# Gates of the gated experts made for two sequences at a time, the first sequence scaled by ScalarE alone, and one block diagonal bias product for each pair

## The chip, the cores and the metric

The kernel runs on the 8 cores of one Trainium2 chip. The cores do not talk to each other: each holds 4 of the 32 sequences and runs the same program on them. The metric is the device time of the slowest core, in microseconds.

## What is computed

The program is a chain of eight sub-layers on a stream x of 32 sequences with 128 tokens of 128 numbers; each one adds its result to x, and reads x through a layer norm. The sixth of them, a mixture of eight gated experts, is the one that the change touches:

```python
def _layernorm(x, axis=-1, eps=1e-05):
    m = jnp.mean(x, axis=axis, keepdims=True)
    v = jnp.var(x, axis=axis, keepdims=True)
    return (x - m) / jnp.sqrt(v + eps)
...
    def _L2_ffn_ref(x, gate_w, gate_b, expert_w, expert_b):
        B, S, D, O, E, K = (4, 256, 128, 128, 8, 2)
        logits = jnp.einsum('bsd,ed->bse', x, gate_w) + gate_b
        if K < E:
            topv, topi = jax.lax.top_k(logits, K)
            keep = jax.nn.one_hot(topi, E, dtype=jnp.float32).sum(axis=-2)
            logits = jnp.where(keep > 0, logits, -jnp.inf)
        gate_score = jax.nn.softmax(logits, axis=-1)
        expert_out = jnp.einsum('bsd,edo->bseo', x, expert_w) + expert_b
        out = jnp.einsum('bseo,bse->bso', expert_out, gate_score)
        return out
...
    x = x + _L2_ffn_ref(_layernorm(x, axis=-1), L2_ffn_gate_w, L2_ffn_gate_b, L2_ffn_expert_w, L2_ffn_expert_b)
    x = x + _L3_xattn_ref(_layernorm(x, axis=-1), ctx_1024, ctx_1024, mask_BxSxS2_fk0)
```

For each token, eight logits are made; the two largest are kept and turned into gates by a softmax; all eight experts are applied to the token, and their results are summed with the gates as weights (six of which are zero). The experts' biases are summed with the same weights.

## The kernel before

A core keeps its four sequences (numbered j = 0 to 3, tokens on the partitions) in SBUF in the tile `chip.x`, in two pairs: pair 0 is sequences 0 and 1, pair 1 sequences 2 and 3. Each sub-layer is a class with one method per engine. The order of the instructions on each engine is written out by hand, and the engines wait for each other by semaphores that only count up; on one engine an instruction that reads what an earlier one wrote waits by a semaphore too. Between two sub-layers VectorE measures each pair (`statistics`, L239 on: `bn_stats`, `bn_aggr`, the variance plus epsilon), GpSimd takes the power -1/2 (L258), VectorE writes the normalised tokens (`normalise`, L266), and TensorE turns them (`turn`, L275), with filling products on an idle tile ahead (`keep_clock`, L229).

`GatedFFN` (from L2020) is the sixth sub-layer.

- TensorE (`tensor`): `route(g)` (L2093) makes the logits of one pair, two products of 8 columns into bank 6. `products(at)` (L2105) makes one piece of the list `PIECES`: the four experts from `first` on for sequence `j`, one product of 512 columns into one of six PSUM banks; the last sequence's first half is cut in two. An f32 product stands in the trace as two records, so a piece is "x2". `turn_gates` (L2112) transposes the gates of the four sequences, `biases(j)` (L2119) multiplies each with the eight biases, and `add_up` (L2132) adds tiles of scaled experts to those sums by products with the identity.
- VectorE (`vector`): the gates are made in ten steps for all four sequences at once (L2191 to L2213): logits plus bias, the eight largest (`max`), logits less the largest (`shifted`), places of the two largest (`max_index`), `match`, `is_kept`, `kept`, their sum, its reciprocal, the gates. Then `take(j, e)` (L2221) adds expert e of sequence j, times its gate, to x. `VECTOR_ORDER` gives the order: experts 0 to 3 of every sequence, with sequences 0 and 1 in turns; a `take` waits for the one before it on the same sequence. Between the last four, of sequence 3, stand the steps of pair 0's statistics. Two adds join what the other engines made of pair 0: the merge (L2232) and the biases (L2235). At the end `chip.add` (L301) updates pair 1.
- ScalarE (`scalar`): copies the turned tokens (`xnT`, L2168), makes the exponential of the shifted logits (L2171), scales experts 4 to 7 of each sequence by their gates into `mixed` (L2162), and copies the transposed gates (`gateT`, L2177).
- GpSimd (`gpsimd`): adds the four scaled tiles of sequences 0, 1 and 2 (L2264, L2268), three adds for each.

The order in which TensorE goes through all this:

```python
        for at in range(1, 4):
            products(at)
        turn_gates()
        products(4)
        products(5)
        for j in range(SEQS):
            biases(j)
        for at in (6, 7, 8):
            products(at)
        add_up(2, self.HALF, self.HALF + 1)
        add_up(3, self.HALF, GATED)
```

Of the kernel before, what the change touches and what calls it, by code (L numbers as in the profile page):

```python
# [28 lines left out]
PAIR = 2  # L29
# [108 lines left out]
def places(arrays):  # L138

    found, at = {}, 0  # L140
    for name, rows, shape in arrays:
# [21 lines left out]
              ("w_expert", 128, (GATED * DIM,)), ("b_expert", GATED, (DIM,))],  # L163
# [1856 lines left out]
class GatedFFN(Phase):  # L2020
# [10 lines left out]
    ROUTE, OUT = TURN[0], TURN[1]  # L2031
# [4 lines left out]
    PIECES = [(0, 4, 4), (0, 0, 4), (1, 4, 4), (1, 0, 4), (2, 4, 4), (2, 0, 4),  # L2036
              (3, 4, 4), (3, 0, 2), (3, 2, 2)]
    SPLIT = {(0, 4): 1, (0, 0): 0, (1, 4): 3, (1, 0): 2, (2, 4): 5, (2, 0): 4,
             (3, 4): 1, (3, 0): 0, (3, 2): 2}

    def __init__(self, chip, p):
# [12 lines left out]
        self.gateT = sb("gated_gateT", [E, COLS])  # L2054
        self.mixed = chip.wide[0][:, 0:SEQS, :].rearrange("p b (e d) -> p b e d", d=DIM)
# [7 lines left out]
    def place(self, j, e):  # L2063

        first = max(at for (b, at) in self.SPLIT if b == j and at <= e)
        return self.chip.bank[:, self.SPLIT[j, first], (e - first) * DIM:(e - first + 1) * DIM]

    def y_made(self, j, e):

        for done, (b, first, size) in enumerate(self.PIECES):  # L2070
            if b == j and first <= e < first + size:
                return done + 1
# [7 lines left out]
    def sum_of(self, j):  # L2080

        if j < PAIR:
            return self.chip.bank[:, self.OUT, seq(j)]
        return self.chip.bank[:, TURN[j - PAIR], seq(PAIR)]

    def tensor(self, pe):
# [3 lines left out]
        def route(g):  # L2090
            pe.wait_ge(chip.xnT_ready, nth(self.p - 1, g))
            for j in range(SEQS)[seqs(g)]:
                last = nc.tensor.matmul(bank[:, self.ROUTE, j * E:(j + 1) * E], chip.xnT[:, seq(j)],  # L2093
                                        w["w_gate"], start=True, stop=True)
            last.then_inc(self.routed, 1)

        def products(at):
            j, first, size = self.PIECES[at]
            if at == 6:
                pe.wait_ge(self.by_scalar, self.HALF)  # L2100
            elif at == 7:
                pe.wait_ge(self.by_vector, self.vector_done(0, 3))
            elif at == 8:
                pe.wait_ge(self.by_vector, self.vector_done(1, 3))
            nc.tensor.matmul(bank[:, self.SPLIT[j, first], 0:size * DIM], chip.xnT[:, seq(j)],  # L2105
                             w["w_expert"][:, first * DIM:(first + size) * DIM],
                             start=True, stop=True).then_inc(self.y_ready, 1)

        def turn_gates():
            pe.wait_ge(self.step_done, self.STEPS)  # L2110
            for j in range(SEQS):
                last = nc.tensor.transpose(bank[0:E, self.ROUTE, seq(j)], self.gate[:, j, :],  # L2112
                                           chip.ident[:, :])
            last.then_inc(self.gates_turned, 1)

        def biases(j):
            if j == 0:
                pe.wait_ge(self.gateT_ready, 1)
            last = nc.tensor.matmul(self.sum_of(j), self.gateT[:, seq(j)], w["b_expert"], start=True,  # L2119
                                    stop=(j < PAIR))  # L2120
            if j == SEQS - 1:
                last.then_inc(self.mixed_up, 1)

        def add_up(j, first, last):
            if j == 3:
                pe.wait_ge(chip.updated, nth(self.p, 0))
# [639 lines left out]
```

## Time and profile before

| | us |
|---|---|
| three timed runs | 214.4, 214.71, 230.82 |
| their median | 214.71 |
| the profiled execution, its own time | 215.05 |
| its span, slowest core (core 5) | 212.2 |
| spans of the eight cores | 210.8 to 212.2 |
| TensorE products busy | 197.7 (93%) |
| VectorE busy | 145.4 (69%) |
| ScalarE busy | 110.7 (52%) |
| GpSimd busy | 48.5 (23%) |

The span runs from the first to the last instruction of the slowest core; the execution's own time has the start and the end of the program around it. Times in the rows below count from the span's start, on core 5. A busy time is a sum over stages: in the gated experts' 14 us, from about 179 to 193 us, the engines take turns, and a busy TensorE may be running filling products.

### The profile page before, as it was taken

Reading aid. Unit: us, or ns where it says so; the run is one execution under the profiler, and the core shown is the slowest. Engines: PE = TensorE matmul, PEld = TensorE weight load, DVE = VectorE, ACT = ScalarE, POOL = GpSimd, SP = SyncE. Lnnn points to the kernel's source line nnn. Section 1 sums busy time; section 2 is a strip of 40 time slices with the busy share of each in tenths; the row PEclk is TensorE's granted clock in tenths of the full one; section 3 lists DMA queues with packets and bytes.
Section 4 is the critical chain, followed back from the end, with each engine's and each line's share of the span. In section 5 each row is a group of like instructions: output and inputs, shape, how many; then the busy total and the mean of one; then the engine's idle time right before and its main releaser. Section 6 shows DMA issues by size and latency. Waiting matters only on the chain.

```text
span 212.1 us, 3655 instructions; the slowest of 8 cores (210.8 to 212.2 us)
## 1 busy us (share of the span) xinstructions
PE 197.7 (93%) x1205; PEld 157.2 (74%) x1205; DVE 145.4 (69%) x515; ACT 110.7 (52%) x291; POOL 48.5 (23%) x89
## 2 busy tenths in 40 slices
PE   8969999889999989999997999999999998999993
PEld 5648989768887867889975756877878786467773
DVE  5468668377679689877587965376556867687733
ACT  2545666755353665645577642466656650271331
POOL 5293540110001021752110001211203014372010
PEclk9979999999999999999999999999999999999999
DMA  5999600000000000000000000000000000000001
GB/s 96 288 313 333 237 3 2 3 0 0 3 0 0 2 0 3 2 2 0 3 0 2 3 0 0 0 0 3 0 3 0 3 0 0 0 0 5 0 0 49
DMA packets 3066, 7.19 MB, mean 34 GB/s; under 512 B 283, under 2 KB 2075, under 8 KB 2664
## 3 DMA queue, kind: packets, MB, share of 16 engines
q1 hardware_dynamic: 3048, 6.97, 10.8%
q8 instruction: 9, 0.15, 0.3%
q14 instruction: 9, 0.07, 0.1%
HBM read 6.71 MB, written 0.26 MB: 33 GB/s over the span
## 4 chain that ended last, share of the span: by engine, by line
PE 69%; DVE 20%; issue 4%; ACT 4%; POOL 1%; POOLq 0%; DVEq 0%
PE bank L780 9%; PE bank L643 7%; PE bank L1011 5%; PE bank L1030 5%; PE bank L766 5%; PE bank L229 5%; PE bank L1387 4%; ACT slots_powers L1857 2%; PE bank L275 2%; PE bank L1357 2%; DVE xn L266 2%; PE bank L2105 2%; PE bank L1720 2%; PE bank L1021 1%; DVE ln_stats L243 1%
## 5 line engine op out<-in xcount | busy, mean ns | idle before, releaser
L258 POOL TENSOR_TENSOR ln_rstd<-ln_shifted_var,minus_half 128x2 f32<-128x2 f32 x16 | 11.3, 704 | 86.0 <-DVE ln_shifted_var L252 84.3
L229 PE MATMUL bank<-idle 128*128 128x256 bf16 x187 | 26.1, 291 | 1.0 <-POOL rms_eps L373 1.0
L780 PE MATMUL bank<-x_v,head_powersT 128*128 128x36 f32 x192 | 24.7, 270 | 0.0
L780 PEld LDWEIGHTS bank<-x_v,head_powersT 128*128 128x128 f32 x192 | 24.0, 191 | 1.0 <-issue 0.3
L229 PEld LDWEIGHTS bank<-idle 128*128 128x128 bf16 x187 | 19.4, 105 | 5.2 <-POOL rms_eps L373 1.0
L852 ACT COPY head_powersT<-bank 128x384 f32<-128x384 f32 x32 | 15.1, 479 | 13.1 <-PE bank L766 12.8
L1082 ACT ACTIVATE wide<-bank,w_tree_in 128x256 f32<-128x256 f32 (+1 forms) x32 | 13.5, 470 | 14.2 <-DVE tree_decide L1116 14.1
L643 PE MATMUL bank<-x_own_kT,head_qT 128*128 128x308 f32 x64 | 20.3, 441 | 0.1
L766 PE MATMUL bank<-w_first,head_powers 128*128 128x128 f32 x96 | 16.0, 281 | 1.6 <-issue 1.3
L1011 PE MATMUL bank<-xnT,w_tree_in 128*128 128x256 f32 (+1 forms) x64 | 17.1, 383 | 0.3 <-ACT wide L1082 0.3
L1030 PE MATMUL bank<-wide,w_tree_out 128*128 128x256 f32 (+1 forms) x64 | 16.5, 379 | 0.0
L766 PEld LDWEIGHTS bank<-w_first,head_powers 128*128 128x128 f32 x96 | 12.0, 151 | 4.3 <-issue 2.1
L1127 DVE SCALAR_TENSOR_TENSOR wide<-bank,w_tree_in,wide 128x256 f32<-128x256 f32 (+1 forms) x32 | 14.0, 479 | 1.1 <-PE bank L1021 0.5
L1116 DVE TENSOR_SCALAR tree_decide<-bank,w_tree_in 128x256 bf16<-128x256 f32 x16 | 7.7, 482 | 9.0 <-PE bank L1011 9.0
L643 PEld LDWEIGHTS bank<-x_own_kT,head_qT 128*128 128x128 f32 x64 | 11.3, 195 | 3.0 <-issue 0.6
L266 DVE TENSOR_SCALAR xn<-x_stream,ln_mean_var,ln_rstd 128x128 f32<-128x128 f32 x32 | 10.4, 366 | 4.2 <-POOL ln_rstd L258 4.2
L1011 PEld LDWEIGHTS bank<-xnT,w_tree_in 128*128 128x128 f32 (+1 forms) x64 | 11.4, 189 | 2.4 <-ACT wide L1082 1.1
L844 ACT ACTIVATE head_powers<-head_below 128x616 f32<-128x616 f32 x16 | 11.6, 727 | 2.2 <-DVE head_below L674 1.9
L1030 PEld LDWEIGHTS bank<-wide,w_tree_out 128*128 128x128 f32 (+1 forms) x64 | 10.9, 190 | 1.0
L275 PE MATMUL bank<-w_first,xn 128*128 128x128 f32 x32 | 6.7, 292 | 4.2 <-DVE xn L266 4.2
L1387 PE MATMUL bank<-wide,w_moe 128*128 128x256 f32 x36 | 9.8, 394 | 0.3 <-DVE wide L1513 0.3
L1357 PE MATMUL bank<-xnT,w_moe 128*128 128x256 f32 x36 | 9.9, 392 | 0.0
(263 smaller groups left out, 407.3 us busy)
## 6 DMA issues: line engine op xcount, KB each, us to landing
w_moe<-in_moe SPq DMA_DIRECT2D x1, 1184.0 KB, 16.0
w_tree_in<-in_tree_in SPq DMA_DIRECT2D x1, 1029.0 KB, 10.7
w_tree_out<-in_tree_out SPq DMA_DIRECT2D x1, 1024.0 KB, 13.2
w_gated<-in_gated SPq DMA_DIRECT2D x1, 584.0 KB, 16.8
w_slots<-in_slots SPq DMA_DIRECT2D x1, 580.0 KB, 13.3
w_masks<-in_masks SPq DMA_DIRECT2D x1, 335.8 KB, 11.7
w_x<-in_x SPq DMA_DIRECT2D x1, 323.5 KB, 7.7
x_stream<-in_x SPq DMA_DIRECT2D x2, 128.0 KB, 4.3
```

The lines of the kernel that those rows point to most:

```text
L229: self.nc.tensor.matmul(self.bank[:, bank, cols(0)], self.idle[:, :], self.idle[:, 0:1].broadcast_to([128, PAIR * TOK]), start=True, stop= ...
L266: last = self.nc.vector.tensor_scalar(self.xn[:, j, :], self.x[:, j, :], self.mean_var[:, j, 0:1], self.rstd[:, j:j + 1], ALU.subtract, AL ...
L643: last = chip.nc.tensor.matmul(chip.bank[:, self.SCORES + quad, 0:QUAD * KEYS], buf.qT[:, quad, seq(j)], self.context.own_kT[:, j, :, :] . ...
L766: last = nc.tensor.transpose(bank[:, self.TURNED + g, c * TOK:(c + 1) * TOK], padded[:, at:at + 128], chip.ident[:, :])
L780: last = nc.tensor.matmul(bank[:, self.SUMS, self.WIDTH * part:self.WIDTH * (part + 1)], buf.powersT[:, part, c * TOK:(c + 1) * TOK], self ...
L852: nc.scalar.copy(buf.powersT[:, q % QUADS, :], bank[:, self.TURNED + g, 0:self.CHUNKS * TOK])\
L1011: nc.tensor.matmul(bank[0:m, self.IN + k % self.IN_BANKS, cols(0)], w_in[:, at:at + m], chip.xnT[:, cols(g)], start=True, stop=True)\
L1030: nc.tensor.matmul(bank[:, self.OUT[g], cols(0)], w_out[0:m, t, c, :], self.masked[0:m, k % self.BUFFERS, cols(g)], start=(k % self.PER == ...
L1082: nc.scalar.activation(self.act_of[0:m, k % self.BUFFERS, cols(g)], bank[0:m, self.IN + k % self.IN_BANKS, cols(0)], ACT.Silu, bias=b_in[0 ...
L1127: nc.vector.scalar_tensor_tensor(out=self.masked[0:m, k % self.BUFFERS, cols(g)], in0=bank[0:m, self.COUNT + c, cols(0)], scalar=target[0: ...
L1357: nc.tensor.matmul(bank[:, self.up_bank(m), cols(0)], w["w_up"][:, self.order[n], :], chip.xnT[:, cols(g)], start=True, stop=True).then_in ...
L1387: nc.tensor.matmul(bank[:, self.OUT[g], cols(0)], w["w_down"][:, k, :], self.units[:, k, cols(g)], start=(n == 0), stop=(n == self.C - 1))\
```

## The change

The gates are made for each pair by itself, pair 0 first: logits, ten steps, exponential, transposition, copy and bias product exist once for each pair. A pair's gates lie side by side in one [128 x 16] tile, so that one transposition and one bias product of 256 columns serve two sequences; for this the biases are stored as a block diagonal of 16 rows and 256 columns. ScalarE scales all eight experts of sequence 0, and VectorE takes experts 0 to 3 of sequences 1, 2 and 3, one sequence after the other. GpSimd adds the eight tiles of sequence 0, the four of sequence 1 and two pairs of sequence 2; TensorE adds the remaining two tiles of sequence 2 and four of sequence 3. The last sequence is made in two pieces, first half first. The statistics of pair 0 come behind the last `take`, in one run.

```diff
-              ("w_expert", 128, (GATED * DIM,)), ("b_expert", GATED, (DIM,))],
+              ("w_expert", 128, (GATED * DIM,)), ("b_expert", PAIR * GATED, (PAIR * DIM,))],
...
+    PIECES = [(0, 4), (0, 0), (1, 4), (1, 0), (2, 4), (2, 0), (3, 0), (3, 4)]
+    BANKS = {(0, 4): 1, (0, 0): 0, (1, 4): 3, (1, 0): 2, (2, 4): 5, (2, 0): 4, (3, 0): 1, (3, 4): 0}
+    SCALAR_ORDER = [(0, 4), (0, 5), (0, 6), (0, 7), (0, 0), (0, 1), (0, 2), (0, 3),
+                    (1, 4), (1, 5), (1, 6), (1, 7), (2, 4), (2, 5), (2, 6), (2, 7),
+                    (3, 4), (3, 5), (3, 6), (3, 7)]
...
-    VECTOR_ORDER = [(0, 0), (1, 0), (0, 1), (1, 1), (0, 2), (1, 2), (0, 3), (1, 3),
-                    (2, 0), (2, 1), (2, 2), (2, 3), (3, 0), (3, 1), (3, 2), (3, 3)]
+    VECTOR_ORDER = [(1, 0), (1, 1), (1, 2), (1, 3), (2, 0), (2, 1), (2, 2), (2, 3),
+                    (3, 0), (3, 1), (3, 2), (3, 3)]
...
+        def turn_gates(g):
+            pe.wait_ge(self.step_done, self.STEPS * (g + 1))
+            nc.tensor.transpose(bank[0:PAIR * E, TURN[g], 0:TOK],
+                                self.gate[:, seqs(g), :].rearrange("p b e -> p (b e)"),
+                                chip.ident[:, :]).then_inc(self.gates_turned, 1)
+
+        def biases(g):
+            pe.wait_ge(self.gateT_ready, g + 1)
+            nc.tensor.matmul(bank[:, TURN[g], cols(0)], self.gateT[:, g, :], w["b_expert"],
+                             start=True, stop=(g == 0)).then_inc(self.mixed_up, 1)
...
-        for at in range(1, 4):
-            products(at)
-        turn_gates()
+        products(1)
+        products(2)
+        turn_gates(0)
+        products(3)
+        biases(0)
         products(4)
+        turn_gates(1)
         products(5)
-        for j in range(SEQS):
-            biases(j)
-        for at in (6, 7, 8):
-            products(at)
-        add_up(2, self.HALF, self.HALF + 1)
-        add_up(3, self.HALF, GATED)
+        biases(1)
+        products(6)
+        products(7)
+        pe.wait_ge(self.halved, self.HALVED[2])
+        add_up(2, 4)
+        add_up(2, 6)
+        for e in (4, 5, 6, 7):
+            pe.wait_ge(self.by_scalar, self.scalar_done(3, e))
+            add_up(3, e, e == 7)
...
+        exps(0)
         act.wait_ge(self.step_done, self.STEPS)
...
+        for j, e in self.SCALAR_ORDER[0:3]:
+            scaled(j, e)
+        exps(1)
+        for j, e in self.SCALAR_ORDER[3:6]:
+            scaled(j, e)
+        take_gates(0)
+        for j, e in self.SCALAR_ORDER[6:8]:
+            scaled(j, e)
+        act.wait_ge(self.step_done, 2 * self.STEPS)
+        for j, e in self.SCALAR_ORDER[8:12]:
+            scaled(j, e)
+        take_gates(1)
+        for j, e in self.SCALAR_ORDER[12:]:
+            scaled(j, e)
...
+        chip.normalise(dve, self.p, 0)
+        chip.normalise(dve, self.p, 1)
+        w.wait(dve)
+        gates(0)
+        gates(1)
+        for j, e in self.VECTOR_ORDER:
             take(j, e)
...
+        chip.statistics(dve, p + 1, 0)
         dve.wait_ge(self.by_vector, self.vector_done(3, 3))
         dve.wait_ge(self.mixed_up, 3)
-        chip.add(dve, p, 1, bank[:, TURN[0]:TURN[1] + 1, seq(PAIR)])
+        chip.add(dve, p, 1, by_seq(bank[:, TURN[1], cols(0)]))
...
+        for a in (0, 2, 4, 6):
+            pool.wait_ge(self.by_scalar, a + 2)
+            halve(a, a + 1)
```

TensorE's instructions in the kernel before, from the second pair's logits to the last piece (L2105 are the pieces, L2112 the transposed gates, L2119 the biases):

```order
L2093 MATMUL bank<-w_gated,xnT 128x8 x2
L2105 MATMUL bank<-w_gated,xnT 128x512 x3
L2112 MATMUL bank<-w_first,gated_gate 8x128 x4
L2105 MATMUL bank<-w_gated,xnT 128x512 x2
L2119 MATMUL bank<-w_gated,gated_gateT 128x128 x4
L2105 MATMUL bank<-w_gated,xnT 128x512
L2105 MATMUL bank<-w_gated,xnT 128x256 x2
```

The same stretch of the changed kernel (L2111 the transposed gates of a pair, L2118 its biases):

```order
L2095 MATMUL bank<-w_gated,xnT 128x8 x2
L2105 MATMUL bank<-w_gated,xnT 128x512 x2
L2111 MATMUL bank<-w_first,gated_gate 16x128
L2105 MATMUL bank<-w_gated,xnT 128x512
L2118 MATMUL bank<-w_gated,gated_gateT 128x256
L2105 MATMUL bank<-w_gated,xnT 128x512
L2111 MATMUL bank<-w_first,gated_gate 16x128
L2105 MATMUL bank<-w_gated,xnT 128x512
L2118 MATMUL bank<-w_gated,gated_gateT 128x256
L2105 MATMUL bank<-w_gated,xnT 128x512 x2
```

The first transposition moved up by one piece, and the first bias product stands ahead of pieces 4 and 5, which are sequence 2, where all biases stood behind them.

VectorE's instructions in the kernel before, from the merge of pair 0 on (L2221 is a `take` of sequence 3, L2242 to L2250 are steps of pair 0's statistics):

```order
L2232 TENSOR_TENSOR x_stream<-x_stream,wide 128x256
L2235 TENSOR_TENSOR x_stream<-bank,x_stream 128x256
L2221 SCALAR_TENSOR_TENSOR x_stream<-bank,gated_gate,x_stream 128x128
L237 MEMSET carrier 128x1
L2242 BN_STATS ln_stats<-x_stream 128x6
L2221 SCALAR_TENSOR_TENSOR x_stream<-bank,gated_gate,x_stream 128x128
L237 MEMSET carrier 128x1
L2245 BN_STATS ln_stats<-x_stream 128x6
L2221 SCALAR_TENSOR_TENSOR x_stream<-bank,gated_gate,x_stream 128x128
L237 MEMSET carrier 128x1
L2249 BN_AGGR ln_mean_var<-ln_stats 128x2
L2250 BN_AGGR ln_mean_var<-ln_stats 128x2
```

The same stretch of the changed kernel, with the `take`s (L2235) that now stand ahead of it, up to the update of pair 1 (L301):

```order
L2235 SCALAR_TENSOR_TENSOR x_stream<-bank,gated_gate,x_stream 128x128 x12
L2250 TENSOR_TENSOR x_stream<-x_stream,wide 128x256
L2254 TENSOR_TENSOR x_stream<-bank,x_stream 128x256
L237 MEMSET carrier 128x1
L243 BN_STATS ln_stats<-x_stream 128x6 x2
L237 MEMSET carrier 128x1
L248 BN_AGGR ln_mean_var<-ln_stats 128x2 x2
L237 MEMSET carrier 128x1
L252 TENSOR_SCALAR ln_shifted_var<-ln_mean_var 128x2
L301 TENSOR_TENSOR x_stream<-bank,x_stream 128x256
```

All twelve `take`s moved ahead of the merge, and nothing stands between the steps of the statistics.

## Rows read from the trace of the kernel before

**Rows 1.** The chain that ended last, 179 to 190 us: start us, us, what.

```profile
179.77 0.14 issue
179.90 0.58 PE bank L2093 x4
...
180.76 0.86 PE bank L2105 x2
181.62 0.36 PE bank L2093 x4
...
182.07 0.20 DVE gated_logit L2191
...
182.30 0.39 DVE gated_top L2194 x4
...
182.90 0.57 DVE gated_top_at L2200 x4
...
184.66 0.20 DVE gated_gate L2213
...
184.91 0.60 PE bank L2112 x4
185.51 1.72 PE bank L2105 x4
```

**Rows 2.** VectorE's timeline, 184 to 192 us: start us, us, instruction, [idle before, released by].

```profile
184.89 2.16 DVE L2221 SCALAR_TENSOR_TENSOR x_stream<-bank,gated_gate,x_stream 128x128 f32<-128x128 f32 x8
187.26 1.71 DVE L2221 SCALAR_TENSOR_TENSOR x_stream<-bank,gated_gate,x_stream 128x128 f32<-128x128 f32 x4 [0.22 <-PE bank L2105]
188.89 0.41 DVE L2232 TENSOR_TENSOR x_stream<-x_stream,wide 128x256 f32<-128x256 f32 x1
189.34 0.42 DVE L2235 TENSOR_TENSOR x_stream<-bank,x_stream 128x256 f32<-128x256 f32 x1
...
191.76 0.42 DVE L301 TENSOR_TENSOR x_stream<-bank,x_stream 128x256 f32<-128x256 f32 x1
```

**Rows 3.** ScalarE's timeline, 184 to 189 us.

```profile
184.88 1.15 ACT L2162 ACTIVATE wide<-bank,gated_gate 128x128 f32<-128x128 f32 x4 [1.72 <-DVE gated_gate L2213]
185.90 0.56 ACT L2177 COPY gated_gateT<-bank 8x512 f32<-8x512 f32 x1
186.37 2.11 ACT L2162 ACTIVATE wide<-bank,gated_gate 128x128 f32<-128x128 f32 x8
```

**Rows 4.** VectorE's timeline at the end of the sub-layer before, both pairs' updates.

```profile
175.57 0.42 DVE L301 TENSOR_TENSOR x_stream<-bank,x_stream 128x256 f32<-128x256 f32 x1
...
176.91 0.42 DVE L301 TENSOR_TENSOR x_stream<-bank,x_stream 128x256 f32<-128x256 f32 x1
```

**Rows 5.** GpSimd beside VectorE: timelines; last, L2264's durations in ns, min/median/max.

```profile
173.84 0.42 POOL L2012 TENSOR_SCALAR wide<-wide 128x256 f32<-128x256 f32 x1 [0.46 <-ACT wide L1874]
...
173.91 0.61 DVE L1967 SCALAR_TENSOR_TENSOR slots_keep<-wide,slots_h 128x256 f32<-128x256 f32 x1
...
188.91 0.71 POOL L2264 TENSOR_TENSOR wide<-wide 128x128 f32<-128x128 f32 x1
...
L2264 POOL TENSOR_TENSOR wide<-wide x6: 452/454/708, 185.6 to 188.9; 128x128 f32<-128x128 f32 x6
```

**Rows 6.** TensorE's timeline behind the gated experts: filling products, then pair 0's turn.

```profile
191.43 2.16 PE L229 MATMUL bank<-idle 128*128 128x256 bf16 x18
193.76 0.44 PE L275 MATMUL bank<-w_first,xn 128*128 128x128 f32 x2 [0.17 <-DVE xn L266]
```

**Rows 7.** Two stretches: length, TensorE busy (records), granted clock, DMA.

```profile
78.00:81.00 3.00, 1.70 (x10) 1.00 0.00 0
10.00:15.00 5.00, 2.88 (x11) 0.79 0.97 314
```

**Rows 8.** The chain that ended last, TensorE's 14 pieces of the last sub-layer.

```profile
204.56 0.43 PE bank L2490 x2
...
208.52 0.46 PE bank L2508 x4
```

More of the change, by code:

```diff
@@ L2124, in add_up @@
-        def add_up(j, first, last):
-            if j == 3:
-                pe.wait_ge(chip.updated, nth(self.p, 0))
-            for e in range(first, last):
-                if j == 3:
-                    pe.wait_ge(self.by_scalar, self.HALF * j + e - self.HALF + 1)
-                else:
-                    pe.wait_ge(self.halved, 3 * j + 3)
-                done = nc.tensor.matmul(self.sum_of(j), chip.ident[:, :], self.mixed[:, j, e - self.HALF, :],
-                                        start=False, stop=(e == last - 1))
-            done.then_inc(self.mixed_up, 1)
+                pe.wait_ge(self.by_scalar, self.scalar_done(0, 3))
@@ L2185, in vector @@
         step = Steps(dve, self.step_done)
-        for g in PAIRS:
-            chip.normalise(dve, self.p, g)
-        w.wait(dve)
-        dve.wait_ge(self.routed, 2)
-        logit, kept, total = self.logit[:, :, :], self.kept[:, :, :], self.total[:, :]
-        step(nc.vector.tensor_tensor(out=logit, in0=bank[:, self.ROUTE, 0:SEQS * E].rearrange(
-            "p (b e) -> p b e", e=E), in1=bc(w["b_gate"], 1, SEQS), op=ALU.add))
-        for j in range(SEQS):
-            last = nc.vector.max(out=self.top[:, j, :], in_=self.logit[:, j, :])
@@ L2195, in vector @@
-        step(last)
-        step(nc.vector.tensor_tensor(out=self.shifted[:, :, :], in0=logit,
-                                     in1=bc(self.top[:, :, 0], 2, E), op=ALU.subtract), False)
-        assert step.count == self.SHIFTED
-        for j in range(SEQS):
-            last = nc.vector.max_index(self.top_at[:, j, :], self.top[:, j, :],
-                                       self.logit[:, j, :])
-        step(last)
-        step(nc.vector.tensor_tensor(
-            out=self.match[:, :, :, :], in0=bc(self.top_at[:, :, 0:TOP_GATED], 2, E),
-            in1=bc(bc(chip.w["moe"]["number"][:, 0:E], 1, SEQS), 3, TOP_GATED), op=ALU.is_equal))
@@ L2206, in vector @@
-        step(nc.vector.tensor_reduce(self.is_kept[:, :, :], self.match[:, :, :, :], AX.X, ALU.add))
-        dve.wait_ge(self.power_ready, 1)
-        step(nc.vector.tensor_tensor(out=kept, in0=self.is_kept[:, :, :], in1=self.power[:, :, :],
-                                     op=ALU.mult))
-        step(nc.vector.tensor_reduce(total, kept, AX.X, ALU.add))
-        step(nc.vector.reciprocal(total, total))
-        step(nc.vector.tensor_tensor(out=self.gate[:, :, :], in0=kept, in1=bc(total, 2, E),
-                                     op=ALU.mult))
```

183 lines of the change are left out of this document (95 added, 88 removed).

## The prediction

> **What bounds the kernel now.** I read the chain that ended last first, from 179 us to the step where the gated experts hand over to the next sub-layer, then VectorE's timeline beside it, then ScalarE's and GpSimd's. The chain [rows 1] runs through TensorE's four waits in turn: gating products, VectorE's making of the gates (from 182.07 to 184.66 + 0.20 = 184.86 us), then TensorE without a break: turning the gates, two expert pieces, the biases. VectorE's timeline [rows 2] has the second half: eight `take`s of sequences 0 and 1 in 2.16 us, a wait of 0.22 us for a piece of TensorE, four `take`s of sequence 2 in 1.71 us, the merge at 188.89, the biases' add at 189.34, and the last update of x at 191.76, after which the statistics of pair 1 and the whole next sub-layer follow. Two things are to be seen. Sequence 2's first `take` began at 187.26 because its piece came off TensorE at 185.51 + 1.72 = 187.23, so TensorE sets that moment. From there on VectorE is busy back to back, so VectorE's own work sets the rest. The question is when each of the two gets there in the changed kernel.
>
> I work on the clock of the profiled core; whatever shifts the update at 191.76 shifts the end, as pair 1 is what the next sub-layer's products wait for (TensorE turns pair 1 before any score).
>
> **The gates, made twice.** Pair 0's logits end at 179.90 + 0.58 = 180.48. In the kernel before, the addition of the bias started 0.09 us after the last logit product (181.62 + 0.36 = 181.98, then 182.07) [rows 1], so `gates(0)` starts at 180.57. One pass over four sequences took 2.79 us. A pass over two leaves out two of four `max` and two of four `max_index`, half of 0.39 and of 0.57 us, 0.48 together; the other eight instructions stay, with half the columns. I give them no gain: the pass takes 2.3 us. No row shows a pass over two, so the bounds are half, 1.4, and the whole, 2.79; I take the value worked out by instructions. `gates(0)` ends at 182.87 and `gates(1)`, behind it on the same engine, at 185.17. The first is 2.0 us earlier than before, the second 0.3 later, and VectorE's `take`s can only start behind the second.
>
> **TensorE up to sequence 2's piece.** A 512-column piece takes 0.86 us (two in 1.72), one transposition 0.15 (four in 0.60), a 256-column product 0.43 [rows 1, 8]. After piece 0 (ends 181.62) and the logits (181.98) come pieces 1 and 2 (183.70), one transposition (183.85), piece 3 (184.71). Now the first bias product waits for the gates copied by ScalarE. ScalarE's scales are 0.255 us apart (four starts from 184.88 to 185.90) [rows 3]: it starts 0.02 us after the gates, at 182.89, does three scales (183.66), the second exponential, three scales, then the copy. The exponential of 16 columns and the copy of 128 columns stand in no row; the copy of 512 columns held the next scale off by 0.47 us (185.90 to 186.37) and a scale of 128 columns by 0.255, so I take 0.25 for each, between nothing and 0.47. That gives 183.91, 184.67 and 184.92. TensorE came to its products 0.14 us after ScalarE's copy of xnT [rows 1], so the bias product starts at 185.06, after a wait of 0.35 us. Then 0.43 (185.49), piece 4 (186.35), a transposition (186.50) and piece 5, sequence 2's first half, at 187.36. Before it was there at 187.23: pieces 4 and 5 now have a bias product and two waits of the pair's own between them, which uses up what the earlier gates gave. If ScalarE were there in time, the piece would come at 187.01.
>
> The wait for ScalarE has behind it on TensorE pieces 4 to 7, and behind these VectorE (sequence 2), ScalarE (sequences 2 and 3) and the last sums; only the first matters. Behind ScalarE's second wait, for `gates(1)` at 185.17, stand sequence 1's scales; ScalarE gets there at 184.92 + 0.51 = 185.43, so it is no wait.
>
> **VectorE from the gates to the last update.** Four `take`s on one sequence are chained by x: with the next independent instruction they occupy 1.63 us (187.26 to the merge at 188.89), while eight that alternate between two sequences took 2.16, that is 0.27 each [rows 2]. Sequence 0 leaves VectorE, which saves four; but sequence 1 is now chained alone: 185.21 + 1.63 = 186.84. So eight alternating became four chained, 2.16 to 1.63, a gain of 0.53 against a start 0.3 later. Then VectorE waits 0.56 us for piece 5 and starts sequence 2 at 187.40, 0.14 later than before.
>
> Then the order itself changes. Before, sequence 3's four `take`s stood between the steps of pair 0's statistics; each filled the time in which the other chain waited, and merge to last update took 191.76 - 188.89 = 2.87 us. Now they stand ahead of the merge, chained. Sequence 3 starts at 189.03 (its piece is there at 187.36 + 0.43 + 0.86 = 188.65), the merge at 190.66, the biases' add 0.45 later as before (188.89 to 189.34) at 191.11. From one such add through the statistics to the next pair's add the sub-layer before took 176.91 - 175.57 = 1.34 us [rows 4], so the last update starts at 192.45. From sequence 3 to there it is 1.63 + 0.45 + 1.34 = 3.42 us against 2.87: 0.55 lost by taking the two chains apart, and 0.14 from piece 5. Sum: 192.45 - 191.76 = +0.69 us.
>
> **What costs nothing.** ScalarE has four scales more, but starts 2.0 us earlier; its last scale waits for piece 7, at 187.36 + 0.43 + 2 x 0.86 = 189.51, and four scales later the sums of sequence 3 end near 190.9, 1.5 us before the add that reads them. GpSimd's adds of pair 0 are done before 188 (their last scale starts at 185.43 + 3 x 0.255 = 186.2, two adds come behind it), with the merge at 190.66; were that cover gone, one add costs 0.45 us [rows 5]. The packed weights of this sub-layer grow by the block diagonal's 128 columns in one load of the first stage; they are first read at 179.90, and no load or queue ahead of it is moved.
>
> **A rule against the change.** GpSimd now adds while VectorE makes the second pair's gates; before it started after all gates. In the trace the two get in each other's way where VectorE reads two tensors from SBUF: the GpSimd add that came 0.02 us behind VectorE's merge took 0.71 us, where most took 0.45, and VectorE's `slots_keep`, which came 0.07 us behind a GpSimd instruction, took 0.61 us, where the merge, of the same shape, took 0.41 [rows 2, 5]. The Trainium skill's page "SBUF — State Buffer", section "Who interferes with whom", says that in such a pair the later one is blocked until the first is through; the trace agrees in kind, with 0.20 to 0.26 us lost. Of `gates(1)`, three instructions of this kind (match, kept, gate) come behind GpSimd's first start. At up to one add each, 3 x 0.45 = 1.36 us; VectorE's wait of 0.56 swallows the first part, and at the measured 0.20 each it swallows all. So I add nothing.
>
> **The rivals.**
> A, the forecast: +0.69. Its own bounds: without the wait for ScalarE, 0.35 less, +0.34; with a pair's pass as long as the whole (2.79), the first gates come 0.49 later, and piece 5 with them: +1.18.
> B, GpSimd's adds hold the second gates up by whole instructions: 1.36 - 0.56 = 0.80 beyond the slack, +1.49. For it: the lengthened instructions in [rows 5]. Against it: they are lengthened by 0.2, not 0.45.
> C, chaining costs VectorE nothing, and what [rows 2] shows for sequence 2 is something else. Sequence 2 then takes 4 x 0.27 = 1.08, sequence 3 waits for its piece at 188.65 and ends at 189.77, and the last update starts at 189.77 + 0.45 + 1.34 = 191.56: -0.20, and -0.55 without the wait for ScalarE. The skill's page "VectorE: DVE Perf Modes", section "The DRAIN you can't avoid", speaks for it: eight copies with a semaphore after each took as long as eight with one at the end. The trace differs: 0.27 apart without a dependence, over 0.4 with.
> D, slower beyond doubt: TensorE's clock falls. TensorE's last sums end near 190.9 instead of after 191.43, its 18 filling products last about 2 us, and pair 0's turn comes 0.69 later than before, so it stands idle for some 1.5 us instead of 0.17 [rows 6]. After an idle 1.3 us the granted clock stayed at 1.00; in the stretch with 2.1 us of idle it was 0.79 on the mean, so part of it ran at 1.2 instead of 2.4 GHz [rows 7]. The point from which it decides lies between. If it fell and stayed low to the end, the last sub-layer's unbroken row of products, 204.56 to 208.98 [rows 8], would double: +4.4, with the 0.69 +5.1. At 1.5 us nearer the harmless row, I think it unlikely.
>
> **How the numbers follow.** The profiled execution took 215.05 us (span 212.2 and 2.85 around it); the median of the three timed is 214.71, 0.34 below. On the first the sum gives 215.74, on the median, which is what is predicted, 214.71 + 0.69 = 215.4. By the cases, on the median: A 215.05 to 215.9, B 216.2, C 214.2 to 214.5, D 219.8. Chances: A 0.70, B 0.13, C 0.11, D 0.03, others 0.03. With 0.3 for the scatter of single runs (214.4 to 215.05), the range 213.9 to 216.7 holds A, B and C. About 2%, 4.3 us, is what a measurement of this kernel can tell from no change; only D goes over it, so faster 0.01, same 0.96, slower 0.03.
>
> **What would show it.** In the changed profile: `gates(0)` from about 1.5 us before the old start, 2.3 us long, and `gates(1)` ending about 0.3 later than the gates did; TensorE waiting for `gateT` ahead of its first bias product; VectorE waiting about half a microsecond ahead of sequence 2; twelve chained `take`s, four in 1.7 us; merge to last update 1.8 us; TensorE idle over a microsecond before pair 0's turn, at clock 1.00. It is wrong if the last update stands less than 0.3 or more than 1.2 us later behind the first logits than it did (191.76 - 179.90 = 11.86 us), if VectorE does not wait for sequence 2, or if the time comes out below 214.7.

## The result and the profile after

The changed kernel takes 216.25 us (median of 4 runs, 216.21 to 216.8) where the kernel before took 214.70: a ratio of 1.0071, 95% interval 1.0052 to 1.0091. That is 1.55 us slower, a difference that can be measured though it lies within 2%. Forecast were +0.69 and 215.4, with a range of 213.9 to 216.7. In the medians and mean spans of the experiments below, executions in which the cores of one die ran over 1% longer than those of the other, at a lower clock, are left out.

The rows below are of core 0, the slowest of the profiled execution (216.21 us, span 214.2). Its first logit product starts at 179.47 (before: 179.90), and times "behind the first logits" count from there. VectorE's timeline, columns as in [rows 2]:

```profile
180.16 0.17 DVE L2202 TENSOR_TENSOR gated_logit<-bank,w_gated 128x16 f32<-128x16 f32 x1 [0.80 <-PE bank L2095]
...
182.41 0.17 DVE L2202 TENSOR_TENSOR gated_logit<-bank,w_gated 128x16 f32<-128x16 f32 x1
...
183.38 0.24 DVE L2216 TENSOR_TENSOR gated_match<-gated_top_at,w_moe 128x32 f32<-128x32 uint32 x1
...
183.87 0.34 DVE L2223 TENSOR_TENSOR gated_kept<-gated_is_kept,gated_power 128x16 f32<-128x16 f32 x1
...
184.86 1.73 DVE L2235 SCALAR_TENSOR_TENSOR x_stream<-bank,gated_gate,x_stream 128x128 f32<-128x128 f32 x4
187.08 3.39 DVE L2235 SCALAR_TENSOR_TENSOR x_stream<-bank,gated_gate,x_stream 128x128 f32<-128x128 f32 x8 [0.49 <-PE bank L2105]
190.59 0.43 DVE L2250 TENSOR_TENSOR x_stream<-x_stream,wide 128x256 f32<-128x256 f32 x1
191.06 0.42 DVE L2254 TENSOR_TENSOR x_stream<-bank,x_stream 128x256 f32<-128x256 f32 x1
...
192.41 0.42 DVE L301 TENSOR_TENSOR x_stream<-bank,x_stream 128x256 f32<-128x256 f32 x1
```

The two passes start at 180.16 and 182.41 and end at 184.86, so they take 2.25 and 2.45 us. VectorE waits 0.49 us for TensorE ahead of sequence 2, and the last update stands 192.41 - 179.47 = 12.94 us behind the first logits, on all eight cores within 0.02. Before it was 11.86 [rows 1, 2]: the sub-layer is 1.08 us longer. The chain that ended last shows what VectorE waited for:

```profile
183.46 0.86 PE bank L2105 x2
184.32 0.00 issue
184.32 0.69 PE bank L2118 x2
185.01 1.05 PE bank L2105 x2
186.07 0.11 PE bank L2111
186.18 0.88 PE bank L2105 x2
...
187.08 0.36 DVE x_stream L2235
```

The bias product (L2118) follows piece 3 at once, takes 0.69 us, and the piece behind it takes 1.05 where the one ahead of it took 0.86.

The other part of the loss lies behind the last update. TensorE's timeline at the hand-over, beside [rows 6]:

```profile
189.41 1.89 PE L2122 MATMUL bank<-wide,w_first 128*128 128x128 f32 x12
191.13 2.16 PE L229 MATMUL bank<-idle 128*128 128x256 bf16 x18
194.40 0.44 PE L275 MATMUL bank<-w_first,xn 128*128 128x128 f32 x2 [1.11 <-DVE xn L266]
```

It idles 1.11 us ahead of pair 0's turn, where it idled 0.17. And this is what follows on core 0, in windows of 1 us with columns as in [rows 7] (busy time of PE, PEld, DVE, ACT and POOL, then the granted clock):

```profile
195.00:196.00 1.00, 0.83 (x8) 0.66 (x6) 0.29 (x2) 0.44 (x2) 0.00 (x0) 1.00 0.00 0
196.00:197.00 1.00, 0.93 (x6) 0.78 (x6) 0.64 (x3) 0.21 (x1) 0.00 (x0) 0.72 0.00 0
197.00:198.00 1.00, 1.00 (x7) 0.73 (x7) 0.67 (x6) 0.72 (x4) 0.00 (x0) 0.50 0.00 0
198.00:199.00 1.00, 1.00 (x7) 0.67 (x6) 0.72 (x10) 0.72 (x4) 0.00 (x0) 0.50 0.00 0
199.00:200.00 1.00, 1.00 (x7) 0.85 (x6) 0.37 (x5) 0.00 (x0) 0.00 (x0) 0.57 0.00 0
200.00:201.00 1.00, 0.98 (x9) 0.74 (x7) 0.00 (x0) 0.74 (x2) 0.00 (x0) 1.00 0.00 0
```

The granted clock goes to 0.50 (1.2 instead of 2.4 GHz) for some 3 us and comes back. On cores 0, 5 and 6, which show this, the next sub-layer's first update comes 8.99, 8.85 and 8.86 us behind the last update; on the other five it comes 7.70 us behind it, as on all eight cores before (all within 0.01). From there to the last update of x it is 10.06 in both kernels. So core 0 lost 1.08 + 1.29 = 2.37 us; its first logits came 0.43 earlier than core 5's before, and the spans differ by about the rest, 214.2 - 212.2 = 2.0.

### The profile page after: what moved, and what is told of

Its sections match the earlier page's. It is cut to its first block, busy times and chain, and to the rows that moved or that the text cites. A ratio compares the mean times of both kernels' runs of the same rounds, so it can differ in the third digit from the quotient of the medians.

```text
span 214.2 us, 3654 instructions; the slowest of 8 cores (212.7 to 214.2 us)
## 1 busy us (share of the span) xinstructions
PE 199.2 (93%) x1199; PEld 157.6 (74%) x1199; DVE 146.5 (68%) x518; ACT 112.1 (52%) x297; POOL 49.5 (23%) x92
## 4 chain that ended last, share of the span: by engine, by line
PE 69%; DVE 19%; issue 4%; ACT 4%; POOL 1%; POOLq 0%; DVEq 0%
PE bank L780 9%; PE bank L643 7%; PE bank L229 6%; PE bank L1011 5%; PE bank L1030 5%; PE bank L766 5%; PE bank L1387 4%; PE bank L2105 3%; ACT slots_powers L1857 2%; PE bank L275 2%; PE bank L1357 2%; DVE xn L266 2%; PE bank L1720 2%; DVE ln_stats L243 2%; PE bank L1021 1%
## 5 line engine op out<-in xcount | busy, mean ns | idle before, releaser
L229 PE MATMUL bank<-idle 128*128 128x256 bf16 x187 | 27.0, 298 | 1.0 <-POOL rms_eps L373 1.0
L229 PEld LDWEIGHTS bank<-idle 128*128 128x128 bf16 x187 | 19.9, 107 | 5.6 <-POOL rms_eps L373 1.0
```

Source lines behind the costliest of these rows:

```text
L229: self.nc.tensor.matmul(self.bank[:, bank, cols(0)], self.idle[:, :], self.idle[:, 0:1].broadcast_to([128, PAIR * TOK]), start=True, stop= ...
```

## The experiments

V stands for the theory that taking VectorE's two chains apart costs the time, K for the one that the granted clock does. "Last update" is the time behind the first logits; "next" is from the last update to the next sub-layer's first update, 7.70 us where the clock stays up, about 8.9 where it falls. "Mean span" is the mean over all eight cores of the timed runs, less the same of the kernel before on the same chip. Rows and idle times are those of core 0.

| kernel | median us | ratio to before [interval] | last update | idle ahead of turn | cores fallen in the profile | mean span, against before |
|---|---|---|---|---|---|---|
| before | 214.70 | 1 | 11.86 | 0.17 | 0 | |
| changed | 216.25 | 1.0071 [1.0052, 1.0091] | 12.94 | 1.11 | 3 | |
| e1_tail | 215.00 | 1.0007 [0.9991, 1.0023] | 11.94 | 0.11 | 0 | +0.13 |
| e2_fill | 215.46 | 1.0026 [1.0013, 1.0040] | 12.93 | none | 0 | +1.10 |
| e3_bias_later | 215.76 | 1.0061 [1.0041, 1.0080] | 12.47 | 1.11 | 3 | +1.15 |
| e4_both | 214.53 | 1.0014 [0.9982, 1.0047] | 11.47 | 0.11 | 0 | +0.03 |
| e5_weave | 214.44 | 0.9996 [0.9977, 1.0016] | 11.88 | 0.11 | 0 | +0.05 |
| e6_pool_late | 216.31 (one run) | | 12.93 | 0.83 | 0 | |
| e7_merge_nowait | 216.06 (one run) | | 12.87 | 1.04 | 1 | |
| e8_gap | 214.67 | 0.9995 [0.9983, 1.0006] | 11.85 | 1.17 | 1 | 0.00 |
| e9_best | 214.06 | 0.9976 [0.9960, 0.9993] | 11.47 | 0.11 | 0 | -0.27 |
| e10_old_apart | 216.28 | 1.0065 [1.0047, 1.0083] | 12.82 | 1.47 | 5 | +1.59 |
| e11_gap6 | 214.48 | 0.9983 [0.9971, 0.9995] | 11.85 | 1.50 | 1 | +0.04 |
| e12_gap_early | 215.64 | 1.0046 [1.0022, 1.0069] | 12.94 | 0.13; 1.25 ahead of the filling products | 0 | +1.08 |

**The old tail behind the new gates.**

```diff
-        for j, e in self.VECTOR_ORDER:
+        for j, e in self.VECTOR_ORDER[:8]:
...
+        take(3, 0)
...
-        chip.statistics(dve, p + 1, 0)
+        nc.vector.bn_stats(chip.stats[:, 0, :], chip.x[:, 0, :])
+        take(3, 1)
...
```

> The changed kernel with VectorE's old tail: the merge behind sequence 2, and sequence 3's takes between the steps of pair 0's statistics. In the changed kernel the last update of x comes 12.93 us behind the first logit product on every core (11.86 in the kernel before), and on 3 of 8 cores the stretch from there to the next sub-layer's first update is 8.9 us instead of 7.70, with the clock at 0.50 for some 3 us. Theory V (the order of VectorE's tail costs most of the stage's loss): sequence 2 starts where it did, 7.61 behind the logits, merge 1.63 later, last update 2.87 behind that: 12.1, that is 0.8 earlier. Theory K (the clock falls because TensorE's idle time before pair 0's turn grew to 1.11 us): with the normalised tokens 0.8 earlier the idle time is 0.3, and no core falls. Both together: 214.9 to 215.1 us against 216.25. Rival (the stage is held up by TensorE or ScalarE whatever VectorE's order): last update stays above 12.7.

The rest of the edit puts `take(3, 2)` and `take(3, 3)` between the later steps, as the kernel before had them. VectorE's timeline:

```profile
187.07 1.71 DVE L2235 SCALAR_TENSOR_TENSOR x_stream<-bank,gated_gate,x_stream 128x128 f32<-128x128 f32 x4 [0.48 <-PE bank L2105]
188.70 0.42 DVE L2250 TENSOR_TENSOR x_stream<-x_stream,wide 128x256 f32<-128x256 f32 x1
...
190.87 0.35 DVE L2235 SCALAR_TENSOR_TENSOR x_stream<-bank,gated_gate,x_stream 128x128 f32<-128x128 f32 x1
...
191.40 0.42 DVE L301 TENSOR_TENSOR x_stream<-bank,x_stream 128x256 f32<-128x256 f32 x1
```

From sequence 2 to the last update it is now 4.33 us instead of 5.33, with the same wait of 0.48 ahead of it. So V holds: 1.00 of the 1.08 us is the tail, and gates per pair with all their products cost 0.08 on balance. With the tail the idle time (0.11 us) and the falls went too, and the whole time is that of the kernel before.

**More filling products.**

```diff
-        chip.keep_clock(pe, 18, 5)
+        chip.keep_clock(pe, 28, 5)
```

> The changed kernel with 28 instead of 18 filling products behind the gated experts, ten more at 0.109 us, so that TensorE has no idle time ahead of pair 0's turn. Theory K: the stage itself stays at 12.93 us, the stretch behind it is 7.70 us on every core, and the time is that of the kernel before plus the stage's 1.08: 215.8 us, 0.4 below the changed kernel. Rival (the longer stretch on three cores has another cause, such as the filling products' other bank): still 8.9 us on some cores, time 216.2.

No core falls, the last update stays at 12.93, and 0.8 us of 1.55 come back, twice what was expected. The mean span is 1.10 above before, which is the sub-layer's 1.08 alone. K holds as a second, separate loss. The median is only 0.6 above before, and the difference lies outside the cores' spans: a run's time less its slowest span is 1.79 us on the mean, where the kernel before has 2.32 on the same chip. Why is open.

**The first bias product behind piece 5.**

```diff
         products(3)
-        biases(0)
         products(4)
         turn_gates(1)
         products(5)
+        biases(0)
         biases(1)
```

> The changed kernel with TensorE's order changed: pieces 4 and 5 (sequence 2) and the second pair's transposition come ahead of the first bias product. Theory T (sequence 2's piece is late because of the bias product, its weights and its wait): the piece comes 0.9 us earlier, VectorE waits no more ahead of sequence 2 and starts it at 7.1 instead of 7.61 us behind the logits; last update at 12.4. Theory V says that this is all there is to gain by TensorE: the 0.8 us of the tail stay. Time 215.6 to 215.8 us if cores still fall in clock, 215.3 if not. Rival (VectorE is held by its own work and not by the piece): no change, 12.9.

The wait ahead of sequence 2 is gone and the merge 0.45 us earlier, as is the last update: 12.47. The falls stay (cores 0, 4 and 7), and the time, 215.76 us, stays above that of the kernel before.

**Both, and a version with the first pair woven into the gates of the second.** e4_both is e1_tail and e3_bias_later together. e5_weave also puts sequence 1's `take`s between the steps of `gates(1)`:

```diff
+        def woven(instruction, g, e):
+            step(instruction, False)
+            if g == 1:
+                take(1, e)
+            dve.wait_ge(self.step_done, step.count)
```

> The changed kernel with both: VectorE's old tail, and pieces 4 and 5 ahead of the bias products. Theories V and T add: sequence 2 at 7.1, merge at 8.7, last update at 11.6 us behind the logits, 0.3 less than in the kernel before; no fall of the clock behind it; 214.4 us. Rival (another engine's chain, ScalarE's last scales and TensorE's last sums, ends near 11.1 plus a wait and takes over): last update above 11.9, and 214.8 or more.

> The kernel with both edits (old tail, pieces of sequence 2 ahead of the bias products) and one more: the first half of sequence 1 is made as second piece, and its four takes stand between the steps of the second pair's gates. Theory V (two chains of dependent instructions on VectorE fill each other's waits): the takes are done when the gates are, near 6.4 us behind the logits, where the gates alone ended at 5.4 and sequence 2 began at 7.1 behind them; merge near 8.1, and then ScalarE's last scales and TensorE's last sums, near 11.1, set the last update: 11.2, 0.7 less than in the kernel before and 1.7 less than in the changed one. Time 0.3% under the kernel before, 214.1 to 214.3. Rival (the gates' steps are slowed by the takes by as much as the takes save): last update at 11.5 as without weaving, and time equal to the kernel before.

e4_both gains 0.39 us up to the last update, but the interval of its time holds no change. That time tells little: in the four longest of its nine runs the granted clock of two or four cores is 0.968 to 0.978, where 0.99 to 1.00 is usual, and the other five took 214.09 to 214.53 us. e5_weave missed 11.2 clearly. Sequence 2 began 1.7 us earlier, at 5.93, and VectorE then waited elsewhere:

```profile
188.84 0.66 DVE L2256 TENSOR_TENSOR x_stream<-x_stream,wide 128x256 f32<-128x256 f32 x1 [0.94 <-POOL wide L2291]
...
192.13 0.42 DVE L301 TENSOR_TENSOR x_stream<-bank,x_stream 128x256 f32<-128x256 f32 x1 [0.44 <-PE bank L2122]
```

The merge waits for GpSimd's sums of sequence 0, and the last update for TensorE's last sums. Once VectorE's own work is out of the way, GpSimd (0.94 us of waiting) and TensorE (0.44) set the end.

**GpSimd held back until the second gates are there.**

```diff
         for a in (0, 2, 4, 6):
+            pool.wait_ge(self.step_done, 2 * self.STEPS)
             pool.wait_ge(self.by_scalar, a + 2)
```

> The changed kernel with GpSimd's first add waiting until the second pair's gates are done. In the changed kernel the second pair's pass takes 2.45 us and the first 2.24; match takes 0.24 instead of 0.19 and the product that makes kept 0.34 instead of 0.18. Theory B (GpSimd's adds hold up VectorE's instructions with two inputs from SBUF): the second pass takes 2.24, match and kept as in the first; sequence 2 still starts at 7.6 us behind the logits, as TensorE's piece sets it, and the last update stays at 12.9: nothing gained. Rival (the second pass is longer because it waits for ScalarE's exponential): 2.45 as before.

VectorE's two lengthened steps are short again:

```profile
183.20 0.19 DVE L2216 TENSOR_TENSOR gated_match<-gated_top_at,w_moe 128x32 f32<-128x32 uint32 x1
...
183.65 0.17 DVE L2223 TENSOR_TENSOR gated_kept<-gated_is_kept,gated_power 128x16 f32<-128x16 f32 x1
```

The pass is 2.24 us long instead of 2.45, so GpSimd's adds cost it 0.21. VectorE waits 0.70 instead of 0.49 ahead of sequence 2, and the last update does not move.

**The merge without a wait that was met long before.** The merge starts 0.47 us behind the last `take`'s start and has two waits; one, for sequence 1's `take`s, is taken away (an earlier wait on the same counter covers it).

```diff
-        dve.wait_ge(self.by_vector, self.vector_done(1, 3))
```

> The changed kernel without the wait for sequence 1's last take ahead of the merge; that wait is met by an earlier wait of the same engine, so the order of the work is the same. In the changed kernel the merge starts 0.47 us behind the start of sequence 3's last take, where the kernel before and the one with the old tail have 0.27 behind the last take of sequence 2. If a wait that is met already holds the engine until the instruction before it is through, the merge starts 0.2 us earlier, and the last update at 12.7 instead of 12.93. If not, it stays at 0.47, and something else about the place holds it.

Merge and last update come 0.06 us earlier, a third of what the theory wanted. The rest of the merge's delay is open.

**Idle time alone, in the kernel before.** e8_gap has 9, e11_gap6 has 6 filling products instead of 18 ahead of pair 0's turn, and nothing else changed.

> The kernel before with 9 instead of 18 filling products behind the gated experts and nothing else: TensorE's idle time ahead of pair 0's turn goes from 0.17 to about 1.15 us, as in the changed kernel. Theory K (the idle time alone makes the clock fall on some cores): the stage stays at 11.86 us behind the logits; in the profile some cores show 8.9 instead of 7.70 us from the last update to the next sub-layer's first, and over the timed executions the mean span of a core rises by 0.2 to 0.5 us (a fifth to a third of the cores at 1.2 us) against the kernel before. Rival (the falls need something else of the changed kernel): 7.70 on all cores and the same mean span.

> The kernel before with 6 instead of 18 fills ahead of pair 0's turn, nothing else changed: TensorE idles about 1.5 us there, as long as in the kernel with the old gates and the two chains apart (1.47), where 5 of 8 cores fell. If the length of the idle time is what makes the granted clock fall, about half of the cores come 8.9 instead of 7.70 us from the last update to the next sub-layer's first update, the mean span of the cores grows by about 0.6 us, and the time by about 0.7 (215.4). Rival (what stands around the idle time, as the later sums and updates of the changed tail do, decides): at most one of 8 cores falls, the mean span stays within 0.2 us, and the time within 0.2 us of the kernel before. The last update stands at 11.86 in either case.

In both one core of eight fell in the profile, and neither the mean span nor the time rose; e11_gap6 idles 1.50 us, longer than the changed kernel:

```profile
193.32 0.44 PE L275 MATMUL bank<-w_first,xn 128*128 128x128 f32 x2 [1.50 <-DVE xn L266]
```

So the length of the idle time alone does not decide. The ratio of e11_gap6, 0.9983, is no gain within the cores: its mean span is 0.04 above that of the kernel before, and a run's time less its slowest span is 1.82 us on the mean, against 2.17.

**The new tail behind the old gates.** In the kernel before, sequence 3's `take`s stand in a row and pair 0's statistics behind them, with 15 filling products.

```diff
-        take(3, 0)
+        for j, e in after_merge:
+            take(j, e)
...
+        chip.statistics(dve, p + 1, 0)
...
-        chip.keep_clock(pe, 18, 4)
+        chip.keep_clock(pe, 15, 4)
```

> The kernel before, with sequence 3's takes in a row and pair 0's statistics in one run behind them, and 15 instead of 18 fills ahead of pair 0's turn so that TensorE has about the idle time there that the changed kernel has. All four ways of making the gates stay as before. Theory V (taking the two chains of VectorE apart costs the time, whatever makes the gates): the last update of the first sub-layer's end stands 12.5 us behind the first logits instead of 11.86 (between 12.3 and 12.9), so 0.65 us longer. Rival (the chains cost only in the changed kernel, by its new products): the last update stays within 0.2 us of 11.86. Theory K (TensorE's idle time ahead of pair 0's turn, behind such a tail, lets the granted clock fall): TensorE idles about 1.1 us there, and on some of the cores the next sub-layer's first update comes 8.9 instead of 7.70 us behind the last update; the time is then above 215.3. Rival (the idle time alone does not do it): 7.70 on every core or all but one, and the time about 215.3.

With no part of the new gates, 216.28 us are as long as the changed kernel's. The last update is 0.97 later, the idle time came out at 1.47, and five cores fell. The chain has one row that the expectation did not:

```profile
190.13 0.36 DVE x_stream L2221
...
190.54 0.41 issue
190.95 0.35 DVE x_stream L2221
```

Ahead of sequence 3's last `take` VectorE stood 0.41 us for nothing that the profile shows, where 0.04 stand between the others; on all cores alike. Without these 0.37 the tail costs 0.60, near the expected 0.65. So the price of the tail is confirmed as to its kind, and its size depends on what stands around it.

**The idle time moved.** TensorE waits for pair 0's variance and runs its filling products only then.

```diff
+        pe.wait_ge(chip.var_ready, nth(self.p, 0))
-        chip.keep_clock(pe, 18, 5)
+        chip.keep_clock(pe, 14, 5)
```

> The changed kernel with its idle time moved: TensorE waits until pair 0's variance is there and only then runs its fills, 14 instead of 18, so that it idles about 1.3 us right behind its last sums and hardly (about 0.2 us) ahead of pair 0's turn, where the changed kernel idles 1.11 us. Nothing else changes: the last update stands at 12.94 behind the first logits. If the granted clock falls for the amount of idle time behind this tail, wherever it stands, about 3 of 8 cores or more come 8.9 instead of 7.70 us from the last update to the next sub-layer's first update, and the time stays near 216.2. Rival (what decides is when the idle time comes, by the kernel with the same idle time a microsecond earlier, where one core in eight fell): at most one core falls, the mean span of the cores is 0.6 us below the changed kernel's, and the time near 215.5 (as with ten more fills).

```profile
189.46 1.89 PE L2122 MATMUL bank<-wide,w_first 128*128 128x128 f32 x12
192.59 1.73 PE L229 MATMUL bank<-idle 128*128 128x256 bf16 x14 [1.25 <-DVE ln_shifted_var L252]
194.45 0.44 PE L275 MATMUL bank<-w_first,xn 128*128 128x128 f32 x2
```

TensorE idles 1.25 us, more than the 1.11 of the changed kernel, but two microseconds earlier. No core falls, and the mean span is +1.08, the sub-layer's loss and no more. With e8_gap and e11_gap6 this shows that it matters when the idle time comes, and the falls can be avoided without one filling product more. That filling products follow the idle time here, where in the others the turn does, was not tried apart.

**The parts that pay, together.** e9_best is e1_tail with both bias products behind piece 6, and ScalarE's wait for the second gates behind sequence 1's scales, which do not stand behind a wait then.

```diff
-        biases(0)
...
         products(5)
-        biases(1)
         products(6)
+        biases(0)
+        biases(1)
```

> The changed kernel with the old tail, TensorE's order pieces 3, 4, the second pair's transposition, pieces 5 and 6, then both bias products, then piece 7, and ScalarE's wait for the second pair's gates moved behind sequence 1's scales, which do not read them. Theories V and T: sequence 2 at 7.02 behind the logits, the merge at 8.65, sequence 3's first take no longer waits for its piece (9.4 instead of 9.6), last update at 11.3, 0.55 less than in the kernel before; no idle time ahead of pair 0's turn. Mean span of a core 0.4 to 0.55 us under the kernel before, ratio 0.997 to 0.998. Rival (TensorE's last sums end last, at 11.5 to 11.9): ratio 0.999 or above.

```profile
185.25 3.35 DVE L2235 SCALAR_TENSOR_TENSOR x_stream<-bank,gated_gate,x_stream 128x128 f32<-128x128 f32 x8
188.52 0.58 DVE L2250 TENSOR_TENSOR x_stream<-x_stream,wide 128x256 f32<-128x256 f32 x1
...
191.34 0.42 DVE L301 TENSOR_TENSOR x_stream<-bank,x_stream 128x256 f32<-128x256 f32 x1
```

Sequences 1 and 2 run without a wait, and the last update comes at 11.47 instead of 11.86. e4_both had it there too, so what e9_best does beyond e4_both did not move it. The time, 214.06 us, is 0.24% below the kernel before, and the interval lies below 1. But of the 0.69 us between the medians (214.75 there) the mean span shows 0.27; the rest lies outside the spans, as in e11_gap6 (1.90 us on the mean against 2.21). The update stands 0.17 later than expected: the merge took 0.58 and not 0.42 us, with GpSimd adding beside it (nine adds from 185.24 to 189.41).

## Why the prediction was right and where it missed

- **The number.** That 216.25 us lies in the stated range is luck. It is above all that the forecast's own case allowed (215.05 to 215.9, with 0.3 for scatter 216.2); the range reached so far for rival B, at 216.2, and B is out, as the next point shows; the falls of the clock brought the time there. The sub-layer's +1.08 is within A's upper bound of +1.18, but that bound stood for a longer pass of the gates, which did not come.
- **The gates.** 2.3 us for a pass by leaving out instructions: 2.25 measured. The second took 0.20 more, for GpSimd (rows `match` 0.24 and `kept` 0.34; e6_pool_late), and VectorE's wait swallowed it, as the prediction had it. By the Trainium skill's page "SBUF — State Buffer", section "Who interferes with whom", an instruction of VectorE with two inputs from SBUF contends with one of GpSimd that reads SBUF. This trace agrees in kind: the loss comes and goes with GpSimd's adds, as 0.05 and 0.17 us and not by whole adds of 0.45. Rival B is out.
- **TensorE up to sequence 2's piece: two errors that nearly cancel.** The wait of 0.35 us for ScalarE ahead of the first bias product did not exist: the product began 4.85 us behind the first logits, as soon as piece 3 was through, where 5.16 was forecast. And the product and the piece behind it took 0.69 + 1.05 us, not 0.43 + 0.86. The piece came 7.59 instead of 7.46 behind the logits, and sequence 2 at 7.61 instead of 7.50. The sizes could have been read from before, two rows below the chain of [rows 1], the biases (four products of 128 columns) and the pieces behind them (512 and 256 columns):

```profile
187.22 1.08 PE bank L2119 x8
188.31 1.50 PE bank L2105 x4
```

  At 0.86 us for 512 columns they would be 0.86 and 1.29, so each is some 0.2 longer, as in the changed kernel, whose bias product is 0.26 and whose next piece is 0.19 longer: some 0.2 us come in where TensorE goes from products of 128 rows to products of 8 or 16, and again on the way back. In e5_weave two bias products side by side take 1.05 us, 0.19 above 2 x 0.43, so the extra comes once for both. That the number of rows is its reason was not tested.
- **The term of the sum that was mis-sized: "0.55 lost by taking the two chains apart".** It is the larger part of the loss, as forecast, but e1_tail puts its price at 1.00. The forecast's 5.05 us from sequence 2 to the last update (1.63 + 3.42) came out as 5.33: 0.05 ahead of sequence 3, and 0.2 ahead of the merge, which started 0.47 behind the last `take`'s start and not 0.27, of which e7_merge_nowait explains 0.06. And the old tail, which took 4.50 before, takes 4.33 behind the new gates, as sequence 3 no longer waits for its piece (0.35 us behind the biases' add; in the chain of before TensorE's piece stands ahead of it, and it is 0.49). 0.28 + 0.17 + 0.55 = 1.00.
- **Rival C is refuted.** `take`s on one sequence start 0.455 us apart (1.73 for four, 3.39 for eight), those on two in turns 0.27. On the Trainium skill's page "VectorE: DVE Perf Modes", section "The DRAIN you can't avoid", eight copies take the same time with a semaphore after each as with one at the end. For these instructions, each reading what the one before wrote, this trace differs: 0.455 against 0.27.
- **The step that failed: rival D, put at 0.03.** TensorE idled 1.11 us, less than the 1.5 forecast, and its clock fell on 3 of 8 cores all the same; "nearer the harmless row" judged by the length alone, and one row with an idle 1.3 us at clock 1.00 was taken for a bound that it is not. The price was wrong as well, in the other direction: the clock came back after 3 us, so a fall cost 1.15 to 1.29 us and not 4.4. As the time is that of the slowest of eight cores, a fall on any of them is enough.

Together: 0.69 forecast; +0.39 by the mis-sized terms (0.11 up to sequence 2, 0.28 from there on) gives the sub-layer's 1.08. The falls come on top: e2_fill takes 0.79 us off the median by removing them. That this adds up to more than 1.55 is the time outside the slowest span again, 1.95 us on the mean of the changed kernel's four runs and 2.1 to 2.3 for the kernel before in the experiments. The stated signs held, but for two: TensorE did not wait for `gateT`, and the clock did not stay at 1.00.

## What to carry to other kernels

Two chains on one engine that fill each other's gaps are worth more than the sum of their instructions shows: before taking them apart, price the second one as chained, and add what stands between chains (here another 0.28 us). Where a change lets TensorE idle, read all cores and all runs, as one core would have shown 7.70 or 8.99 us by chance. Read the spans beside the time: a few tenths of a microsecond can lie outside them (e11_gap6). A large rewrite whose parts nearly cancel (0.08 us for all the new gates) can be told from its one bad part by swapping the halves both ways, as e1_tail and e10_old_apart do.

## What the hardware showed that was not expected

- Whether the granted clock fell went by when TensorE idled, and not by how long alone. Behind the changed tail more idle time went with more falls, in one profile each: 0.83 us none of 8 cores, 1.04 one, 1.11 three (twice), 1.47 five. But 1.50 us some 1.1 us earlier in e11_gap6 went with one, and 1.25 two microseconds earlier in e12_gap_early with none. In the seven profiles with 0.8 us or more ahead of the turn 14 of 56 cores fell; in the seven others, none of 56.
- Which cores fell goes with an earlier event. In the first stage most cores show a fall of some 3 us too. Of the 56 cores, 24 had it late (the granted clock from 11 to 13 us still at 0.93 or more), and none of these fell again at the hand-over; all 14 falls are among the 32 that had it sooner or not at all. On the seven cores that show both falls, in four kernels, the second begins 184.3 us behind the beginning of the first every time. So something that differs from core to core and from run to run, and is settled early in the run, seems to set the moment at which idle time tells. What it is stays open.
- An engine can stand 0.41 us for nothing that the profile shows, at the same instruction on all eight cores (e10_old_apart). What lies behind it was not tried.
